# Two-token row statistics, a gate computed from rows that are not normalised, and a mixed tile order in a graph-attention and expert kernel

### What is the reference?

```python
def _layernorm(x, axis=-1, eps=1e-05):
    m = jnp.mean(x, axis=axis, keepdims=True)
    v = jnp.var(x, axis=axis, keepdims=True)
    return (x - m) / jnp.sqrt(v + eps)

# attention, hidden = _layernorm(x)
e_k = leaky_relu(einsum('bid,bjd->bij', hidden * a_k, hidden), 0.2)      # k = 0..3
alpha = softmax(where(adj == k + 1, e_k, ...), axis=-1)
x = x + matmul(alpha, hidden)
# experts, x is now _layernorm(x)
logits = einsum('bsd,de->bse', x, gate_w) + gate_b
top_probs, top_idx = lax.top_k(softmax(logits), 2)                       # then made to sum to 1
hidden = silu(einsum('bsd,edh->bseh', x, w1)) * einsum('bsd,edh->bseh', x, w2)
x = x + einsum('bseo,bse->bso', einsum('bseh,eho->bseo', hidden, w3), dispatch)
```

### What was edited?

The statistics: one `bn_stats` reads two graphs' rows of a token in turn, element by element, so that its two halves are the statistics of the two; `bn_aggr` goes. The gate (`scaled` stands right behind the leaky part, `logit` behind the row maximum): the rows that are transposed are those of `stage` itself, the gate's weights are centred once (`gwc`: the mean over the features, made by PE, is taken off), and the product is scaled by the norm (`scaled`) before the bias is added; `x2` goes. The tiles: S = 12 buffers, whole tiles first for three turns, then 12 whole, 8 lone and 11 mixed spread among one another, then the last 5 mixed. The third weight: SP copies the first two alone (256 KB), and PE reads the tile's word itself, behind a tile's up and ahead of its transpose, and addresses the third in `wts`. Words hold a row number rather than a number of 128 rows. ACT's padding DMAs move to tiles 4 to 35, ahead of which it waits for `padrow`; SP's waits for the table, the padding and the lone words move ahead of tile 36; five `real` values are loaded instead of eight. DVE's `xn` goes ahead of its addition to the rows.

```diff
-    S = 8
+    S = 12
+    SURE = (TOKENS - E * (W2 - 1)) // W2
+    PAIRS = TOKENS // W2 - SURE
+    LAST = 5
+    wholes = [("whole", i) for i in range(SURE)]
+    lones = [("lone", i) for i in range(E // 2)]
+    mixed = [("mixed", i) for i in range(PAIRS)]
+    first = EARLY_TURNS * S
+    TILE = wholes[:first] + spread(mixed[:-LAST], spread(lones, wholes[first:])) + mixed[-LAST:]
...
-                row = ((word & (MARK - 1)) << (P.bit_length() - 1)) + ((word >> BITS) & 1)
+                return nc.s_assert_within(word & (MARK - 1), 0, ROWS - W2,
+                                          skip_runtime_bounds_check_because="places lie in their area")
-                sp.dma_start(we[:, u, a, :], wts[:, ds(e * EW, EW)]).then_inc(s_we[u], 16)
+                sp.dma_start(we[:, u, a, :], wts[:, ds(e * EW, UP)]).then_inc(s_we[u], 16)
             sp.wait_ge(s_table, 16)
-            load_turns(EARLY_TURNS, WHOLE, lambda n, u: load_whole(0, n, u, tile_word))
+            sp.wait_ge(s_lone, 1)
+            sp.wait_ge(s_padded[0], (E + 1) * 16)
             sp.wait_ge(s_real, 1)
-            load_lone_turns(0)
-            load_turns(WHOLE + LONE, TURNS_EACH, lambda n, u: load_mixed(0, n, u))
-            for u in range(S):
-                sp.wait_ge(s_z[u], real[u])
+            for j in range(EARLY_TURNS * S, TILES - S):
+                load_tile(0, j)
+            real = [sp.value_load(real_i[0:1, u:u + 1], min_val=(TURNS_EACH - 1) * 32, max_val=TURNS_EACH * 32)
+                    for u in range(S - LAST, S)]
+            for j in range(TILES - S, TILES):
+                load_tile(0, j)
+            for u in range(S - LAST):
+                sp.wait_ge(s_z[u], TURNS_EACH * 32)
+            for u in range(LAST):
+                sp.wait_ge(s_z[S - LAST + u], real[u])
...
-                    act.wait_ge(s_sh, s + 1)
-                    wait(act, s_x2Tp, g - 1)
-                    for t in range(T):
-                        last = nc.scalar.activation(
-                            x2[:, g % 2, t * D:(t + 1) * D], stage_v(g % SB)[:, t, 0:D], ACT.Identity,
-                            scale=norm[:, b, 1, t, 0:1], bias=norm[:, b, 1, t, 1:2])
-                    act.wait_ge(s_x2Tp, g + 1)
+                    act.wait_ge(s_x1Tp, g + 1)
-                    nc.scalar.activation(x2T[:, :], psE[:, :], ACT.Copy).then_inc(s_x2T, 1)
+                    nc.scalar.activation(x1T[:, :], psE[:, :], ACT.Copy).then_inc(s_x1T, 1)
+                if j == 4:
+                    act.wait_ge(s_pad, 2)
+                    act.wait_ge(s_padrow, 1)
+                if 4 <= j < 4 + E:
+                    pad(0, first_list, ROW, j - 4)
+                if 4 + E <= j < 4 + 2 * E:
+                    pad(1, second_list, ROW2, j - 4 - E)
...
+                return v.bn_stats(stats[:, b, ln, t:t + 2, :].rearrange("p t c -> p (t c)"), rows)
-                    for t in range(T):
-                        last = v.bn_stats(stats1[:, t, :], X[:, s % XQ, t * D:(t + 1) * D])
+                    for t in range(0, T, 2):
+                        last = two_stats(s % 2, 0, t, X[:, s % XQ, t * D:(t + 2) * D].rearrange("p (t d) -> p d t", t=2))
-                        last = v.bn_aggr(mv[:, s % 2, 0, t, :], stats1[:, t, :])
+                    dve.wait_ge(s_L, g + 1)
+                    dve.wait_ge(s_sh, s)
+                    wait(dve, s_logit, g)
+                    v.tensor_tensor(scaled[:, :, :], psL[:, ds(h0 * T * E, T * E)].rearrange("p (t e) -> p t e", t=T),
+                                    norm[:, (s + 1) % 2, 1, :, 0:1].to_broadcast([P, T, E]), ALU.mult
+                                    ).then_inc(s_scaled, 1)
...
+                    dve.wait_ge(s_scaled, g + 1)
+                    wait(dve, s_bestix, g)
+                    v.tensor_tensor(logit[:, :, :], scaled[:, :, :],
+                                    gbias[:, :].unsqueeze(1).to_broadcast([P, T, E]), ALU.add).then_inc(s_logit, 1)
-                        last = v.bn_stats(stats2[:, t, :], stage_v(g % SB)[:, t, 0:D])
+                        last = two_stats((s + 1) % 2, 1, t,
+                                         stage_v(g % SB)[:, t:t + 2, 0:D].rearrange("p t d -> p d t"))
-                        last = v.bn_aggr(mv[:, (s + 1) % 2, 1, t, :], stats2[:, t, :])
+                if s == 2:
+                    v.tensor_tensor(gwc[:, :], gwt[:, :], psL[:, 0:E], ALU.subtract).then_inc(s_gwc, 1)
...
+                    mm(psL[:, 0:E], mean[:, :], gwt[:, :], start=True, stop=True).then_inc(s_wmean, 1)
-                    pe.wait_ge(s_x2, g + 1)
-                        last = nc.tensor.transpose(psE[:, t * D:(t + 1) * D], x2[:, g % 2, t * D:(t + 1) * D],
+                    pe.wait_ge(s_x1, g + 1)
+                        last = nc.tensor.transpose(psE[:, t * D:(t + 1) * D], stage_v(g % SB)[:, t, 0:D],
-                        last = mm(psL[:, c:c + E], x2T[:, t * D:(t + 1) * D], gwt[:, :],
+                        last = mm(psL[:, c:c + E], x1T[:, t * D:(t + 1) * D], gwc[:, :],
+            def experts_early(r, j):
+                return [expert(pe.value_load(etable_i[0:1, ds(2 * j, 1)]))] * 2
+            def experts_whole(r, j):
+                return [expert(pe.value_load(table_i[0:1, ds(2 * j, 1), r]))] * 2
+                if kind == "lone":
+                    return [2 * i, 2 * i + 1]
+                if kind == "mixed":
+                    return [expert(pe.value_load(table_i[0:1, ds(2 * SURE + 2 * i + a, 1), r])) for a in range(2)]
+                if experts:
+                    e = experts()
-                                      at_down[t][:, c * D:(c + 1) * D],
+                                      wts[:, ds(e[t] * EW + (UP + c * D), D)],
```

More of the change, by code:

```diff
@@ L53, in gnn_then_moe, with spread @@
     EARLY_TURNS = (EARLY * T * P - E * (W2 - 1)) // W2 // S
+    LAST = 5
+    def spread(a, b):
+        n, k = len(a) + len(b), len(a)
+        return [a[(i + 1) * k // n - 1] if (i + 1) * k // n > i * k // n else b[i - i * k // n] for i in range(n)]
+    wholes = [("whole", i) for i in range(SURE)]
[3 more added lines that the diff above has]
+    TILE = wholes[:first] + spread(mixed[:-LAST], spread(lones, wholes[first:])) + mixed[-LAST:]
+    COPIES = [sum({"whole": 1, "lone": 0, "mixed": 2}[TILE[i][0]] for i in range(j % S, j + 1, S))
+              for j in range(TILES)]
     HB, SB, XQ = 3, 6, 6
@@ L104, in gnn_then_moe @@
         stage = sb("stage", [P, SB, T * ROW])
-        x2 = sb("x2", [P, 2, C])
-        x2T = sb("x2T", [P, C])
+        x1T = sb("x1T", [P, C])
+        mean = sb("mean", [P, P])
+        gwc = sb("gwc", [P, E])
+        scaled = sb("scaled", [P, T, E])
         gwt = sb("gwt", [P, E])
@@ L330, in fixed @@
                 body(j // S, j % S, lambda d: first <= j + d < end)
-            at, last = (first + turns * S) // S, (end - 2) // S
+            at, last = first // S + turns, (end - 2) // S
             for j in range(first - ahead, at * S):
@@ L335, in tiles @@
                     between(j)
-            for upto_turn, what in (*parts, (last, None)):
-                with eng.Fori(at, upto_turn) as n:
-                    for u in range(S):
[L339 to L342, removed]
+            with eng.Fori(at, last) as n:
+                for u in range(S):
+                    body(n, u, lambda d: True)
             for j in range(last * S, end + 1):
@@ L1129, in _ @@
             for r in range(TOP):
-                n0 = r * TURNS_EACH
-                tile(r, n0 - 1, S - 1, None, None, own=False)
-                for u in range(S):
-                    tile(r, n0, u, in_whole, down_whole if u else None)
-                    if r == 0 and u == 2:
+                experts_first = experts_whole if r else experts_early
+                tile_at(r, -1)
+                for j in range(S):
+                    tile_at(r, j)
+                    if r == 0 and j == 2:
@@ L1142, in _ @@
-                for n in range(n0 + WHOLE + LONE, n0 + TURNS_EACH):
-                    for u in range(S):
-                        tile(r, n, u, in_mixed, down_mixed if (n, u) > (n0 + WHOLE + LONE, 0) else down_lone,
-                             ahead=(n, u) < (n0 + TURNS_EACH - 1, S - 1))
-                tile(r, n0 + TURNS_EACH, 0, None, down_mixed, ahead=False, own=False)
+                        tile(r, n, u, lambda: weights_whole(r, n, u),
+                             lambda: experts_first(r, (n - r * TURNS_EACH) * S + u - 1))
```

260 lines of the change are left out of this document (117 added, 143 removed).

### What does the profiler show before the change?

How to read it: one execution, slowest core, us unless ns; L and a number is a source line. 1 busy time by engine, 2 the same in 40 slices (tenths; PEclk the granted TensorE clock), 3 DMA queues, 4 the chain that set the end, 5 groups by cost and what they waited for, 6 DMA issues and landing times.

```text
span 818.7 us, 17860 instructions
## 1 busy us (share of the span) xinstructions
PE 710.3 (87%) x4420; PEld 572.1 (70%) x4420; DVE 543.1 (66%) x2118; ACT 437.5 (53%) x1075; POOL 514.9 (63%) x664
## 2 busy tenths in 40 slices
PE   3788888888888887697999998977899999999872
PEld 1355555555555555586899998967799999999772
DVE  3779999999999999765666665543444444444231
ACT  4689999999999997232333332322233333333220
POOL 3124777777777777677767675654466666766443
PEclk9889999999999999589999999999999999999997
DMA  7233433332222210267999985888888888858880
GB/s 187 58 91 99 123 118 119 119 114 91 80 83 83 83 40 28 81 209 227 318 306 311 328 279 130 285 287 296 279 265 267 294 276 270 268 155 298 279 300 3
DMA packets 127449, 154.07 MB, mean 188 GB/s; under 512 B 16362, under 2 KB 98545, under 8 KB 127378
## 3 DMA queue, kind: packets, MB, share of 16 engines
q1 hardware_dynamic: 107008, 115.63, 44.5%
q0 software_dynamic: 15616, 34.38, 12.1%
q10 hardware_dynamic: 4754, 3.25, 1.3%
HBM read 52.28 MB, written 41.19 MB: 114 GB/s over the span
## 4 chain that ended last, share of the span: by engine, by line
POOL 28%; issue 27%; PE 20%; SPq 15%; DMA 4%; ACT 3%; DVE 1%; POOLq 1%; DVEq 0%; ACTq 0%
POOL first_list L559 14%; PE psS L1101 9%; SPq L419 5%; PE bank L1124 5%; POOL second_list L571 5%; SPq L415 5%; PE psS L993 4%; POOL norm L542 3%; SPq L401 3%; POOL out_dram L583 2%; ACT late L656 2%; DMA second_list<-xin 2%; PE bank L1113 1%; POOL stage L527 1%; POOL negmean L536 1%
## 5 line engine op out<-in xcount | busy, mean ns | idle before, releaser
L1101 PE MATMUL psS<-xT,late 128*128 128x256 f32 (+1 forms) x1280 | 249.8, 343 | 4.4 <-DMA late<-wts 2.3
L1101 PEld LDWEIGHTS psS<-xT,late 128*128 128x128 f32 x1280 | 202.7, 195 | 21.5 <-issue 4.5
L666 ACT ACTIVATE silu<-psS 128x512 f32<-128x512 f32 x144 | 86.0, 597 | 206.4 <-PE psS L1101 206.4
L583 POOL DMA_INDIRECT out_dram<-xin x144 | 141.6, 983 | 80.4 <-issue 53.5
L571 POOL DMA_INDIRECT second_list<-xin x144 | 141.9, 985 | 79.1 <-issue 52.0
L958 DVE TENSOR_TENSOR hid<-silu,psS 128x512 f32<-128x512 f32 x144 | 98.9, 687 | 134.5 <-PE psS L1101 127.9
L559 POOL DMA_INDIRECT first_list<-stage,slot x128 | 127.3, 994 | 50.3 <-issue 35.8
L993 PE MATMUL psS<-late,hT 128*128 128x512 f32 x256 | 126.6, 640 | 21.9 <-ACT late L656 20.8
L1124 PE MATMUL bank<-late,hid 128*128 128x128 f32 x1024 | 135.8, 276 | 0.1
L964 DVE SCALAR_TENSOR_TENSOR xin<-bank,xin 128x128 f32<-128x128 f32 x288 | 87.8, 346 | 70.3 <-PE bank L1124 64.9
L1124 PEld LDWEIGHTS bank<-late,hid 128*128 128x128 f32 x1024 | 124.6, 192 | 0.4 <-issue 0.4
(11 more groups left out here) (152 smaller groups left out, 913.4 us busy)
## 6 DMA issues: line engine op xcount, KB each, us to landing
late<-wts SPq DMA_DIRECT2D x160, 384.0 KB, 3.8
xin<-second_list SPq DMA_DIRECT2D x48, 262.0 KB
X<-in_x_dram SPq DMA_DIRECT2D x32, 256.0 KB, 2.9
late<-in_adj_dram SPq DMA_DIRECT2D x32, 256.0 KB, 3.4
xin<-first_list SPq DMA_DIRECT2D x48, 134.0 KB
xin<-second_list SPq DMA_DIRECT2D x48, 131.0 KB
wts<-in_L_ffn_w_dram SPq DMA_DIRECT2D x48, 128.0 KB
xin<-first_list SPq DMA_DIRECT2D x48, 67.0 KB
```

The source lines that it names most:

```text
L583: pool.indirect_dma_start(out_rows[:, :], bass.IndirectOffsetOnAxis(ap=xin[:, u, k, DEST:DEST + 1].bitcast(i32), axis=0), xin[:, u, k, 0:D ...
L666: nc.scalar.activation(silu[:, w, :], psG[w], ACT.Silu).then_inc(s_silu[u % TURNS], 1)
L1101: last = mm(out[:, c * W2 + rows.start:c * W2 + rows.stop], at[:, half * H + c * P:half * H + (c + 1) * P], xT[:, w, rows], start=True, st ...
```

### What were the times without the change?

| what | value |
|---|---|
| timed runs, median | 824.17 us (822.02 to 825.97) |
| the profiled execution | 820.67 us, span 818.7 us |
| PE, DVE, ACT, POOL busy over the span | 87%, 66%, 53%, 63% |
| first stage with its tail | 0 to about 347 us |
| round 0, first tile's up to round 1, first tile's up | 349 to 583 us |
| round 1 | 583 to 819 us |

### Did it help?

The kernel now needs 6.6% less time.

The changed kernel takes 768.9 us (median; 765.8 to 770.8), beside 823.1 us for the kernel before on the same chip: a ratio of 0.934 [0.929, 0.938], 54 us less. Forecast were 798 us in a range of 772 to 816, so the direction was right, and the fall that was forecast, 26 us, is half of the one that came. The profiled execution has a span of 769.1 us, 49.6 less than before.

The account below looks back on a forecast made before the run. DVE's step was taken to bound the first stage, and SP's late issuing for mixed tiles to idle PE in the rounds. Terms 0 - 2.5 - 15 + 0.5 - 9 = -26 us from 824.17 gave 798 us, range 772 to 816.

Parts of the forecast that it names:

- The statistics: First stage, DVE: four bn_stats at 0.50 us each, from row L883, leave the step unchanged; about 0, from -19 to +10.
- rival A: First stage: the alternating read costs no more than reading in order (0.32 us); another 19 us less, 779; chance 20%.
- `scaled`'s wait: First stage, DVE: waiting for the gate's product and POOL's norm costs 0; if cover failed, every 0.1 us costs 2.7.
- less room than said: First stage: ACT loses four operations, 1.64 us a step, and falls to some 15.6 of 20 us.
- The tail: End of first stage: without x2, DVE's two waits for the product (1.67 and 0.99 us) go; -2.5 us (0 to -5).
- The rounds: Both rounds: PE's idle 17.2 and 10.7 us, waiting for rows, fall to 2 each; -15 and -9 us.
- the passage: Between rounds: its 19.8 us path stays unchanged, PE stands still some 5 us; 0 to +3, taken as +0.5.
- SP's 86 us against PE's 90: Rounds, 31 tiles from tile 36: SP's issuing keeps up with PE; twelve slots add some 11 us of lead.
- costed at 0 "in itself": Rounds: copying 256 rather than 384 KB relieves DMA engines at 0.92, but is worth 0 among whole tiles, PE being full.
- PE's register load: Rounds, PE: load and decoding are covered by the up of 1.73 us; cost 0, bounds 0 and +25.
- rival B: PE's register load waits for an empty queue, uncovered in 128 tiles: 845, or 880 at ACT's median; chance 11%.
- Moved work: ACT's padding moved to tiles 4 to 35, SP's waits ahead of tile 36, xn ahead of DVE's addition: 0.

Follow-up runs that it names:

- forms: Changed kernel plus 72 extra DVE operations, eight per form of reading order, at step 6: 0.33 us each in order or two rows in turn, 0.49 at 64 bytes.
- stage_only: Kernel before with only the new first stage (statistics, gate, no x2); tile order, 8 slots and 384 KB copies as before: 809.6 us, ratio 0.984.
- load3: Changed kernel with each PE register load tripled; the extra loads fell away in building, so it is the changed kernel again: 768.9 us.
- old_order_slots12: Changed kernel with the old tile order (48 whole, 8 lone, 16 mixed), keeping 12 slots: 768.4 us, ratio 0.935.
- old_order_slots8: Changed kernel with the old tile order (48 whole, 8 lone, 16 mixed) and 8 slots instead of 12: 790.4 us, ratio 0.960.
- old_order_slots8_xn_behind: Changed kernel with old tile order, 8 slots, and DVE's xn operations moved behind the addition again: 792.8 us, ratio 0.963.
- load4: Changed kernel with each expert's number on PE worked out from four loads of its word: 958.4 us, ratio 1.167.
- scaled_behind: Changed kernel with scaled moved behind the row maximum on DVE, directly ahead of logit: 773.4 us, ratio 0.938.

### Why was the prediction wrong?

**The statistics (0 forecast, -19 to +10 as bounds).** The step that failed is the choice between its ends. The row taken, L883, walks at 64 bytes; the change's operation reads two rows in turn, each of which runs on, and the two are not priced alike. Its price is the lower bound, 0.33 (forms and the kernel itself), rival A's. With it the prediction's own sum is 4 x 0.33 + 0.13 - 2.12 = -0.67 us a step; `scaled`'s wait, costed at 0, gives back 0.33 in every other step, which makes -0.50, and the trace shows 9.12 beside 9.67, -0.55; the 0.05 left lie in small distances elsewhere. Over 27 steps that is -15 us; stage_only measured -13.4, the profile -12.2 with its tail. Single profiles can't tell these apart: in that of load3, the same kernel, the first up starts at 332.08, 4.7 us earlier. The Trainium skill's rule, "VectorE: DVE Perf Modes", section "The TRN2 errata", which the prediction put aside, gave an estimate of 0.327 us; forms has 0.329 in order and 0.330 in turn, and the rule misses the 0.49 at 64 and 128 bytes. The rule that had seemed to support L883, "SBUF — State Buffer", section "Door 1", that each access to another 16-byte line pays, agrees with the 0.49 at 64 and 128 bytes and not with the 0.33 of two rows in turn, where each access goes to another line too: the measurement decides.

**The rest of the first stage.** ACT has less room than said, 17.23 of 20 us where 15.6 was forecast: the shorter step alone makes 16.5 of it (15.6 x 9.67 / 9.12), the rest was not traced. The tail (-2.5) gave nothing: from the last start of DVE's first operation of a step to the first up 28.6 us passed before (320.42 to 349.06) and 28.7 after (308.08 to 336.82). There DVE waits for the gate's product as it did, though nothing of `x2` is left in its path:

```profile
319.54 0.23 DVE L799 TENSOR_TENSOR scaled<-bank,norm 128x64 f32<-128x64 f32 x1 [2.79 <-PE bank L1063]
```

The prediction took the whole wait away with `x2`. PE's queue shows what holds the product back there: the attention products of a later group stand ahead of it, and they take 2.08 us.

```profile
316.36 2.08 PE L1032 MATMUL bank<-h,probT 128*128 128x128 f32 x8
318.23 1.27 PE L1063 MATMUL bank<-gwc,x1T 128*128 128x16 f32 x8
```

The copy that the product reads ends at 317.17, 1.06 us before the product starts. PE's granted clock is 0.59 on the mean from 316 to 336, as it was from 328 to 348 before. That another order on PE would mend this was not tried.

**The rounds (-24 forecast, -34 measured, and the passage +0.5 forecast, -3 measured).** The cause was right: SP is late with the rows, and PE is full once it isn't. Two sizes were off. First, idle time is not all that a stall costs. The earlier trace rows give 17.2 us idle in round 0; but at the pace of 2.84 us for whole and 2.90 for other tiles, which both kernels keep where nothing is late, the 67 tiles up to the last real one take 191.4 us (48 x 2.84 + 19 x 2.90), and before they took 214.5. The stalls cost 23.1 us. The difference counted as busy: after a pause PE's granted clock was lower (0.80 from 555 to 563.5, between its levels of 1.2 and 2.4 GHz), and an up that takes 1.95 us took 3.47, in the kernel before:

```profile
557.89 0.41 PE L1113 MATMUL bank<-ident,xin 128*128 128x128 f32 x2 [2.54 <-DVE xin L971]
558.14 1.20 PE L1124 MATMUL bank<-late,hid 128*128 128x128 f32 x8
559.13 3.47 PE L1101 MATMUL psS<-xT,late 128*128 128x128 f32 x16
```

Round 1 goes the same way: 71 tiles from first up to last, 217.2 us before, 203.4 after, and 203.0 at pace, so 10.7 us idle cost 14.2. Second, of the stalls I left 2 us in each round; 1.4 and 0.4 stayed.

**Order or slots.** The prediction reckoned with both: SP's 86 us against PE's 90 for the mixed-up tiles, and four more tiles of lead. old_order_slots12 shows that the lead alone does it. Sixteen mixed tiles at 3.4 us of SP (two pairs of 1.71) against 2.9 of PE lose 8 us, and the lead of four tiles is 11.5. The new order is worth 9 us only where the lead is short. The third weight in place makes the lead possible: 12 slots of 2 x 512 columns take what 8 of 2 x 768 took. Its copy is also shorter, which the prediction costed at 0 "in itself": right among whole tiles, whose pace is 2.84 us in both kernels, and wrong among mixed ones, where it is worth 10 us with 8 slots.

**The passage.** "None of these is changed" was wrong: the load on the DMA engines is. With 8 slots and the old order SP is still issuing copies for idle tiles when the last real rows are to be scattered and loaded; after, all of it is issued by 527.4 us, 14.5 us ahead of the first load of round 1. That this load made the passage longer is not shown. It takes 21.7 us at a DMA share of 0.82 (stage_only), 20.7 at 0.66 (old_order_slots8), 17.7 at 0.64 (old_order_slots12) and 16.7 at 0.35, but 23.5 at 0.72 (old_order_slots8_xn_behind), and 0.66 and 0.64 don't explain 3 us. With 8 slots it lies between 19.8 and 23.5 us, with 12 at 16.7 and 17.7, so the slots have a part in it; which, stays open. The some 5 us for which PE was to stand still are 0.9 (15.82 of 16.74 us busy).

**PE's register load (0).** Right, and rival B's point of decision too: load and decoding against the up. load4 crosses it. Rival B's reason, a load that waits until PE's queue is empty, is not what the trace shows. (Its 880 us at ACT's median is a slip: 128 times 0.67 + 0.1 us is 99, and 897.) The one load of a whole tile and its decoding end 1.0 us after the start of the up of 1.73 us: 0.7 to spare.

**Moved work (0).** `xn` ahead of the addition gave nothing that could be measured (old_order_slots8_xn_behind). The padding's place was tried in no run of its own.

Put together, from 823 us: first stage -13, SP's pair written out -8, copy -10, slots (with the order, which adds nothing to them) -22: 770, beside 769 measured.

### What carries over to other kernels?

Price a new access pattern from a row that walks memory in the same way, or keep the bound: two rows 512 bytes apart read in turn and a walk at 64 or 128 bytes are not alike, though both jump at each element. Size a stall by the pace of the undisturbed tiles, not by the idle time, since a slower clock after a pause counts as busy. And where a queue is late on the mean of a stretch by less than the lead can hold, more slots mend it without any new order; look for the buffer that frees the room.

### What did the runs show of the hardware that was not expected?

- On DVE, an operation that waits for the result of the one right ahead of it starts 0.11 to 0.12 us later than with another one between them (behind `scaled` 0.25 us against 0.14 behind `logit`; behind `leaky` 0.71 against 0.59).
- On DVE, eight operations in a row on 256 elements take 0.33 us each when they read in order or two rows 512 bytes apart in turn, and 0.49 at steps of 64 or 128 bytes (forms).
- A pause of 0.84 us of PE in the first stage was at times followed by a lower granted clock, and the scores behind it took 5.40 us where they take 3.70. From 60 to 310 us that befell 2 of 14 pauses in the changed kernel (at 263.89 and 301.79) and 4 of 13 in scaled_behind, and two steps together became 1.4 us longer, once in the former and three times in the latter; the kernel before had such pauses too (13, of 0.81 to 0.84 us), and its clock stayed at 1.00 there. What decides it is not shown. PE's timeline and two stretches of 1 us (the clock of 0.50 is the lower of PE's two levels, 1.2 GHz):

```profile
254.92 3.70 PE L997 MATMUL psS<-late,hT 128*128 128x512 f32 x8
...
263.89 5.40 PE L997 MATMUL psS<-late,hT 128*128 128x512 f32 x8 [0.84 <-ACT late L655]
```
```profile
264.00:265.00 1.00, 1.00 (x2) 0.52 (x3) 1.00 (x4) 0.79 (x4) 0.86 (x3) 0.63 0.12 39
265.00:266.00 1.00, 1.00 (x2) 0.33 (x1) 1.00 (x5) 1.00 (x6) 1.00 (x1) 0.50 0.00 0
```

- A register load on PE takes 0.31 to 0.36 us (medians), begins within 0.25 us of the first matmul of the up ahead of it, and is hidden by that up; four of them, with the decoding of four words, made the kernel 190 us slower.
